# Two input arrays of a streaming kernel trade places in the order of declaration

### Which function is being tuned?

```python
x_reg = input_data @ W_lin.T + b_lin                 # input_data [512, 12500]
emb = input_data @ factors                           # factors [12500, 16]
sum_squared = jnp.square(emb.sum(axis=1))
squared_sum = (jnp.square(input_data) @ jnp.square(factors)).sum(axis=1)
h = jax.nn.relu(emb @ W1.T + b1)                     # W1 [128, 16]
h = jax.nn.relu(h @ W2.T + b2)                       # W2 [64, 128]
dnn_out = h @ W3.T + b3
x = x_reg + 0.5 * (sum_squared - squared_sum)[:, None] + dnn_out
return (0.5 + jax.nn.sigmoid(x) * 5.0).squeeze()
```

### What was edited?

The dictionary of the inputs names `groups` first and `first` second, and the parameters of `build` trade places with it, so that each name still stands for the same array. The transfers, their order, their sizes and all instructions of the engines are the same; the order in which the inputs are declared, and so possibly the addresses in HBM at which the arrays lie, are not.

```diff
-def build(nc, first, groups, ends, params, out):
+def build(nc, groups, first, ends, params, out):
...
-    arrays = {"first": first, "groups": groups, "ends": ends, "params": params}
+    arrays = {"groups": groups, "first": first, "ends": ends, "params": params}
     args = [nc.dram_tensor(name, a.shape, F32, kind="ExternalInput").ap() for name, a in arrays.items()]
     args.append(nc.dram_tensor("out", (B,), F32, kind="ExternalOutput").ap())
     build(nc, *args)
```

### What did one profiled run look like?

How to read it: one execution, slowest core, us unless ns; L and a number is a source line. 1 busy time by engine, 2 the same in 40 slices (tenths; PEclk the granted TensorE clock), 3 DMA queues, 4 the chain that set the end, 5 groups by cost and what they waited for, 6 DMA issues and landing times.

```text
span 72.6 us, 1415 instructions
## 1 busy us (share of the span) xinstructions
PE 57.4 (79%) x523; PEld 11.0 (15%) x523; DVE 37.4 (51%) x87; ACT 35.3 (49%) x37; POOL 2.1 (3%) x8
## 2 busy tenths in 40 slices
PE   0799978779779777977977887797797789799940
PEld 0212101010110100101010010111101001034910
DVE  4655562474375257347436635733753562489520
ACT  5262562464266257336526624633652572486630
POOL 7400000000000000000000000000000000000000
DMA  1999999999999999999999999999999999993000
GB/s 13 345 399 424 424 424 429 410 429 424 415 420 434 410 420 420 424 420 415 420 429 415 415 420 424 424 415 420 424 415 424 429 410 420 387 409 100 0 0 1
DMA packets 4185, 26.69 MB, mean 368 GB/s; under 512 B 468, under 2 KB 600, under 8 KB 1240
## 3 DMA queue, kind: packets, MB, share of 16 engines
q1 hardware_dynamic: 4184, 26.67, 89.5%
HBM read 26.66 MB, written 0.00 MB: 367 GB/s over the span
## 4 chain that ended last, share of the span: by engine, by line
DMA 59%; DVE 17%; PE 17%; issue 2%; ACT 0%; DVEq 0%; SPq 0%
DMA xw<-groups 59%; PE emb L277 14%; DVE sq L248 8%; DVE fsq L221 2%; DVE gz L246 2%; PE fin L277 2%; DVE sq L228 2%; PE h L328 1%; DVE ones L225 1%; DVE line L267 1%; DVE s L270 0%; ACT sig L216 0%; DVE zeros L223 0%; PE sums L277 0%; DVE y L272 0%
## 5 line engine op out<-in xcount | busy, mean ns | idle before, releaser
L200 ACT ACTIVATE sq<-xw 128x1280 f32<-128x1280 f32 x24 | 30.5, 1270 | 32.3 <-PE emb L277 27.5
L277 PE MATMUL emb<-sq,gz 128*18 128x512 f32 x200 | 27.2, 614 | 10.3 <-DVE sq L248 9.7
L277 PE MATMUL emb<-xw 128*17 128x512 f32 x192 | 26.0, 615 | 0.3
L248 DVE TENSOR_TENSOR sq<-xw 128x768 f32<-128x768 f32 x24 | 22.8, 949 | 0.0
L221 DVE SCALAR_TENSOR_TENSOR fsq<-xw 128x64 f32<-128x64 f32 x24 | 5.4, 225 | 28.1 <-PE emb L277 25.9
L277 PEld LDWEIGHTS emb<-sq,gz 128*18 128x18 f32 x200 | 4.2, 96 | 31.9 <-ACT sq L200 30.7
L277 PEld LDWEIGHTS emb<-xw 128*17 128x17 f32 x192 | 3.4, 96 | 22.5 <-DMA xw<-groups 20.8
L246 DVE TENSOR_REDUCE gz<-fsq 128x4 f32<-128x64 f32 x24 | 5.3, 222 | 0.8
L281 PE MATMUL sums<-zeros 32*128 32x128 bf16 x1 | 0.3, 284 | 1.8 <-DVE pick L227 1.8
L193 ACT ACT_TABLE_LOAD x1 | 1.3, 1283 | 0.7 <-PEq L410 0.7
L277 PE MATMUL emb<-xe,xw 128*17 128x128 f32 x32 | 1.4, 274 | 0.0
(11 more groups left out here) (42 smaller groups left out, 13.0 us busy)
## 6 DMA issues: line engine op xcount, KB each, us to landing
xw<-groups SPq DMA_DIRECT2D x23, 1058.0 KB, 8.8
xe<-ends SPq DMA_DIRECT2D x4, 256.0 KB, 9.3
xw<-first SPq DMA_DIRECT2D x1, 580.0 KB, 3.5
par<-params SPq DMA_DIRECT2D x1, 102.0 KB, 9.3
out<-y SPq DMA_DIRECT2D x1, 2.0 KB
```

The lines of the kernel that those rows point to most:

```text
L200: nc.scalar.activation(sq[:, r, 0:SHARE], samples(r, 0, SHARE), ACT.Square).then_inc(act_squared, 1)
L248: nc.vector.tensor_tensor(sq[:, r, SHARE:XW], x, x, ALU.mult).then_inc(dve_squared, 1)
L277: return nc.tensor.matmul(acc, weights, data, start=False, stop=True, skip_group_check=True)
```

### How long did it take before?

| what | value |
|---|---|
| time, median of 3 | 74.3 us |
| time of the profiled execution | 74.4 us |
| its span from first to last instruction | 72.6 us |
| TensorE matmul busy | 57.4 us (79%) |
| VectorE busy | 37.4 us (51%) |
| ScalarE busy | 35.3 us (49%) |
| transfers, share of 16 DMA engines | 89.5% of the span |
| read from HBM | 26.66 MB |
| share of the transfers of `groups` in the chain that ended last | 59% |
| granted TensorE clock | 1.00 |

### What did the forecast say?

The prediction took the transfers to bound the kernel, with all 16 DMA engines full at 421 to 422 GB/s. With nothing but array places changed, its sum was zero: 74.3 us, with a range of 73.8 to 74.8.

### Faster or slower?

The edit hardly moved the run time (+0.42%).

The changed kernel takes 74.68 us (8 runs, 74.53 to 74.80) against 74.34 us for the kernel before (8 runs, 74.22 to 74.47): a ratio of 1.0042 with a 95% interval of 1.0031 to 1.0054. The medians differ by 0.34 us. The profiled execution took 74.69 us, its span is 72.9 us (72.6 before).

What follows compares the result with a forecast made beforehand.

Steps and rivals of the forecast that it cites:

- whatever is gained or lost must come from the rate of the stream: Stream of transfers: 26.66 MB at 421 GB/s are 63.3 us; one per cent in rate is 0.63 us.
- no instruction, byte or wait changes: Whole kernel: the change removes and adds no instruction, byte or wait, and can only move the arrays' places in HBM.
- the steady rate holds: Steady stretches of the stream: 421 to 422 GB/s, swinging without a trend, like full engines rather than memory collisions.
- the sum is zero: Whole kernel: no gain or loss in total, so the time stays 74.3 us; 0.58 for within 0.2%.
- full engines: Stream of transfers: all 16 DMA engines over 90% busy, their share 1.01 to 1.02 in the steady stretches.
- The rival of the prediction: Stream: rows read together share memory parts, 415 GB/s, stream 64.2 us, kernel 75.2 us; chance 0.22 for slower by over 0.2%.

### Why was the prediction wrong?

**The main cause.** The change moved the 0.59 MB that the kernel reads first from the head of the inputs to behind 25.6 MB of groups. There their transfer starts less evenly, and its last part lands 0.40 us later (4.60 instead of 4.20 us). TensorE could begin on the first transfer at 4.64 us instead of 4.24, and on the last group at 63.95 instead of 63.70; the time went from 74.34 to 74.68 us. With the same data put 25.6 MB deep in their own array, under the old order of declaration, the kernel took 74.66 us (ratio 1.0035, 1.0018 to 1.0052); with them at the head of the groups' array, under the new order, 74.41 us (1.0002, 0.9987 to 1.0016).

**The step that failed: "whatever is gained or lost must come from the rate of the stream".** That no instruction, byte or wait changes was right, and so was that the steady rate holds: 420 to 422 GB/s, 2.58 us per group, in both kernels. The prediction took from it that the sum is zero, and so it looked at the 63 us of streaming and gave the first two microseconds of it no term. The term that was missing is the delay of the slowest of the first packets, and it isn't one of the rate: in the second and third of the 40 slices the rate was 345 and 399 GB/s before, 304 and 451 after, no less in sum. The prediction took full engines from a share that is the mean of all 16, and a mean can't show that one of them lags. Of the 128 packets of the first transfer, with a median of 179 ns, the longest took 788 ns before and 1,167 ns after. In the four profiles with these data at the head or 1.1 MB in, the longest took 708 to 788 ns, and the last packet of that transfer ended at 3.80 to 3.84 us; in the four with them 25.6 MB deep, 856 to 1,167 ns, and 4.17 to 4.24 us. The profile before had hints of it: that transfer took 3.5 us from issue to landing, where 0.594 MB at 421 GB/s are 1.4 us, and the second of the 40 slices ran at 345 GB/s, well under the rest. How much a move would add could not be read from them.

**Why a delay at the start is not absorbed.** Each transfer is complete at the last of its semaphore's 16 increments. The increments for the first transfer were 0.31 us apart before and 0.90 after, those for the last group 0.46 and 0.89. The mean of the 16 for the last group was the same, 63.43 before and 63.41 after; only the latest came later, at 63.91 instead of 63.66. It was so in the second profile of the changed kernel (mean 63.37, latest 63.83) and with the first data 25.6 MB deep under the old order (63.40 and 63.85). With 36,864 bytes more in front of them the mean was later too (63.68 and 64.08). That the spread is carried is measured. The rest is how I read the records: each increment belongs to one engine with an equal share of the rows, all engines are busy (their mean share was 1.00 to 1.02 from 5 to 65 us), so that a late one has no idle time in which to catch up, and the ring of 4 slots waits for the latest.

**Why 0.40 us became 0.25.** The kernel before paid part of the same price a little later. From the first transfer to the second group it needed 5.30 us (4.24 to 9.54), the changed one 5.16 (4.64 to 9.80). Before 10 us of the span, 10 packets of the groups took over 400 ns in the kernel before and 1 in the changed one, where the median is 324. What ends up in the time is the lag of the latest increment once all first packets are in. With the first data 13.4 MB deep they arrived 0.21 us later, but evenly (a spread of 0.27 us), and the last group was only 0.06 us later. From the start of the last group to the end, all nine profiled executions took the same to within 0.05 us (their times less that start are 10.7 us), so what one gains or loses has happened by then. Before and after, the profiled executions took 74.4 and 74.69 us; 0.25 of these 0.29 us stand at the last group. Between the medians there are 0.34 us; the executions of one kernel scatter over 0.25 us and more, so the rest isn't assigned.

**The rival of the prediction.** It expected a slower kernel only by a lower rate, 415 GB/s and 75.2 us. No stretch of 10 us between 10 and 60 us shows it: none is under 420. The measured time lies in the range of 73.8 to 74.8 us, near its upper end, but the forecast was no change, with only a chance of 0.22 for slower.

The Trainium skill's page "HBM Reference", section "Specifications (TRN2)", gives about 425 GB/s for a core that streams alone, bounded by its 16 DMA engines. The traces agree: 420 to 424 GB/s in the stretches of 10 us from 10 to 60 us, wherever the groups lay. The Trainium skill's page "DMA: Bandwidth & Descriptors", section "Latency and other measured facts", says that an access to HBM takes 0.2 us on average and 2 us at high load. The first packets of the kernel before and the changed one took from 0.2 to 1.2 us, the moving of their 4,640 bytes included, and lie between the two; that the place of the data shifts them is what these runs add.

**What stays open.** Why depth costs time in the first packets isn't settled: the trace shows neither addresses nor what a packet waits for. Nor is it known whether the delay grows evenly (4.18, 4.43 and 4.57 us at 1.1, 13.4 and 25.6 MB) or in steps, or what places beyond 26 MB would do. The granted clock did drop in the profile after (0.53 from 72 us on, 1.00 until then), but behind the last matmul, and so cost nothing.

### What carries over to other kernels?

In this kernel, whose transfers are saturated, a delay of the latest part of the first transfers was carried to the end, though the mean rate had made up for it within the first 5.5 us. Look at the first landing, and at how far apart the increments of one transfer come, beside the steady rate before calling a change of layout neutral. Here it paid to lay what is read first near the beginning of the inputs (at the head or 1.1 MB in, not 25.6 MB in); it is worth 0.3 to 0.4% of a 74 us kernel, and the steady rate didn't depend on it. An effect of this size needs many executions side by side on the same chip, since single ones scatter by as much.

### What did the runs show of the hardware that was not expected?

The order in which inputs are declared can change the time of the same program: 1.0042 here. Data read first, 25.6 MB deep, were usable at 4.55 to 4.62 us in four profiles (of three layouts); at the head, or 1.1 MB in, at 4.18 to 4.22 us in four others. In the changed kernel the spread between the increments of one transfer stayed the same to within 0.01 us (0.90 at the first transfer, 0.89 at the last group) over 59 us of full streaming.
